# A bidirectional LSTM and a decoder LSTM on one core: cell state, gates and tanh in PSUM in the late stretches, and another prologue

## The chip, the core and the metric

The kernel runs on one core of a Trainium2 chip. The metric is the device time of one execution in microseconds (us). The engines are TensorE (PE, its weight loads shown as PEld), VectorE (DVE), ScalarE (ACT), GpSimd (POOL) and SyncE (SP). Each takes its own instructions in order and waits on semaphores.

## The reference, cut to what matters

```
idx = clip(x[..., None] + arange(-4, 5), 0, 50256)          # x: [16, 512] token ids
h   = einsum('btkh,ohk->bto', emb[idx], W) + b              # [16, 512, 64]
z   = layernorm(h)
h_fwd, h_bwd = lstm(z, Wf, Uf, bf), lstm(z, Wb, Ub, bb, reverse=True)   # last states, H = 128
dec = lstm(repeat(concat(h_fwd, h_bwd), 512), Wd, Ud, bd)   # all 512 states
h   = h + dec @ Wo + bo
h   = h + moe_top2_of_6(layernorm(h))
# lstm step: i, f, g, o = split(z + h @ U); c = f * c + i * g; h = o * tanh(c)
```

So there are 512 steps of two independent recurrences (forward and backward), and then 512 steps of one more recurrence. The batch is 16, so a step's vectors are 128 x 16.

## The kernel before, in words

The kernel is `tower`, one block with an instruction stream for each engine. Tokens come in 64 chunks of 128 rows (8 time steps x 16). Products in float32 are made of three float16 products (hi x hi, hi x lo, lo x hi), so each h is kept as `hhi` and `hlo`, each weight as `hi` and `lo`.

**One LSTM step** of direction d is this chain. PE adds 12 products of h into `z_igo` and `z_f` (`recur`, L530; 8 with `hhi`, then, after a wait for `hlo`, the forget gate's and three more). ACT takes the forget gate's sigmoid into `gf` (L365), the sigmoid and tanh of i and g (L367, L368) and the sigmoid of o (L376). DVE multiplies `gf` by c (`forget`, L875), makes the new c in one scan (`cell`, L883), ACT takes tanh(c) into `tc` (`act_cell`, L380), DVE makes `hhi` (L888) and the same product in float32, `h32` (L890) (`hidden`), and `hlo` = `h32` - `hhi` (`low`, L895). `gf`, `tc`, `h32` and `cs` (c) lie in SBUF; in the decoder c alone lies in PSUM, as `c_dec` in the bank `z_f_b` (L145).

**Four stages.** (1) The prologue (`for j in range(-LEAD, 0)` on each engine, L336, L452, L647, L863) embeds the first six chunks, three from each end: gather of rows by POOL (L280, L314), transposes of the float32 rows by PE (L589, L592), their hi part by ACT (L396 to L402), their lo part by DVE (L816), 15 products with the convolution's weights (L604), then `hx`, bn_stats, bn_aggr, `ve`, `rstd` (POOL, L306), `xn` and its transpose (L582, L416). It also splits the LSTM's weights (L463, L869). (2) `pair` (L426, L431, L609, L924): 32 blocks of 8 steps of both directions, 28 of them in a hardware loop. The two directions take turns, and the embedding of the chunks still missing is written out between the half steps: half step h of eight calls `embed(h, ...)` on each engine. On DVE the order is `hidden` of one direction, `front` of the other (`forget`, the first one's `low`, `cell`, `embed`); the loop begins with `hidden` of direction 0. (3) `pair_apart` (L442, L633, L934): 32 blocks of 8 steps with no embedding. DVE's order in a step is forget, cell (forward), forget, cell (backward), hidden, low (forward), hidden, low (backward). (4) `chunk` (L484, L701, L976): 64 blocks of 8 decoder steps. Between its steps lie the output projection, the second layernorm, the router and the six experts of the chunks before; s in what follows is the step within the block. ACT's `relu2` (L482) takes part of the experts' second layer at s = 7, DVE's `fx` (L990) the normalised row at s = 2.

The order around each wait is written out by hand. These lines of stage 4 say what stands ahead of tanh(c) on ACT at s = 7, and what stands between the scan and `hidden` on DVE at s = 0 (L489 to L493, L1000 to L1004, L1017 to L1021):

```
if first and s == 7:
    relu2(i - 1, 0)
    relu2(i - 1, 1)
if steps:
    act_cell(0, c_dec, dat, ddc, i * STEPS + s + 1)

if s == 0:
    if first:
        dve.wait_ge(f_proj, i)
    route(i - 1, 4)
    v.tensor_scalar(pr[:], ex[:], exr[:], None, ALU.mult)
```

## Time and profile before

| | |
|---|---|
| median of 3 runs | 1823.07 us (1823.03 to 1824.31) |
| the profiled execution | 1825.34 us, its span 1823.5 us |
| busy | PE 85%, PEld 71%, DVE 79%, ACT 61%, POOL 14% |
| PE clock granted | 0.77 of full speed on average in the prologue, 0.5 (1.2 of 2.4 GHz) in all the rest |

A share of busy time is an average over the four stages. A PE that counts as busy need not be what the others wait for: its rows are pipelined, and the ends of them are modelled. The start times of the rows in a timeline say more: the distance from one instruction to the next one that depends on it is what a recurrence is made of.

### The profile page before, as it was taken

To read this page: it belongs to the slowest core of one execution; us is meant where nothing else is said; L and a number is where in the kernel's file an instruction comes from. 1 tells how busy PE (TensorE), PEld (TensorE's weight loads), DVE (VectorE), ACT (ScalarE), POOL (GpSimd) and SP (SyncE) were. 2 spreads that over 40 slices of the span, in tenths; PEclk is the share of its full clock that TensorE was granted. 3 is DMA by queue.
4 is the path that set the end of the run, shared out by engine and by line. 5 is a ranking of instruction groups with operands and counts; after the bars stand their busy time and mean duration, and the time that the engine had idled before them with its cause. 6 is when DMAs were issued, how large, how long until landed. Compare 5 with 4: busy or idle time off the path is not lost.

```text
span 1823.5 us, 78427 instructions
## 1 busy us (share of the span) xinstructions
PE 1555.4 (85%) x25216; PEld 1297.9 (71%) x25216; DVE 1446.0 (79%) x9964; ACT 1111.0 (61%) x8726; POOL 256.2 (14%) x341
## 2 busy tenths in 40 slices
PE   5999999999877777777768888888888888888887
PEld 4888888888666666666656777777777777777775
DVE  5999999999788888888876777777777777777776
ACT  4777777777677777777754444444545444445443
POOL 3222222222000000000001111111111111111111
PEclk7555555555555555555555555555555555555555
DMA  3111111111000000000000000000000000000000
GB/s 112 40 39 40 45 39 39 41 44 33 3 1 0 0 0 0 0 0 0 0 1 3 2 3 2 2 3 2 2 3 2 3 2 2 3 2 3 2 2 4
DMA packets 17737, 23.81 MB, mean 13 GB/s; under 512 B 12709, under 2 KB 12710, under 8 KB 17702
## 3 DMA queue, kind: packets, MB, share of 16 engines
q0 software_dynamic: 5120, 18.88, 3.7%
q1 hardware_dynamic: 12582, 4.50, 1.0%
...
q14 instruction: 17, 0.14, 0.0%
...
## 4 chain that ended last, share of the span: by engine, by line
DVE 36%; issue 32%; PE 14%; ACT 9%; POOL 8%; DVEq 1%; DMA 0%; POOLq 0%; ACTq 0%
PE z_igo_f L521 7%; DVE csf L883 6%; POOL ex L349 6%; DVE csb L883 5%; DVE gfcf L875 5%; DVE hhif L888 4%; DVE rT_lo L816 4%; PE z_f_f L521 3%; ACT gff L365 3%; DVE gfcb L875 3%; DVE h32b L890 3%; ACT tcf L380 2%; PE z_igo_b L521 2%; POOL rstd L347 2%; DVE h32f L890 1%
## 5 line engine op out<-in xcount | busy, mean ns | idle before, releaser
L521 PEld LDWEIGHTS z_igo_f<-hhif,hi 128*128 128x128 f16 x3072 | 222.8, 105 | 315.9 <-DVE hhif L888 301.0
L521 PE MATMUL z_igo_f<-hhif,hi 128*128 128x16 f16 x3072 | 311.5, 182 | 144.1 <-DVE hhif L888 136.1
L365 ACT ACTIVATE gff<-z_f_f 128x16 f32<-128x16 f32 x1024 | 186.3, 182 | 373.1 <-PE z_f_f L521 369.3
L521 PE MATMUL z_igo_f<-hhif,lo 128*128 128x16 f16 x3072 | 288.4, 175 | 0.0
L521 PE MATMUL z_igo_f<-hlof,hi 128*128 128x16 f16 x3072 | 233.9, 175 | 0.0
L521 PEld LDWEIGHTS z_igo_f<-hhif,lo 128*128 128x128 f16 x3072 | 231.2, 109 | 0.0
L888 DVE SCALAR_TENSOR_TENSOR hhif<-gof,tcf 128x16 f16<-128x16 f32 x1024 | 176.9, 173 | 57.6 <-ACT tcf L380 25.9
L875 DVE TENSOR_TENSOR gfcf<-gff,z_f_b 128x16 f32<-128x16 f32 x512 | 87.5, 171 | 144.4 <-ACT gff L365 136.2
L895 DVE TENSOR_TENSOR hlof<-h32f,hhif 128x16 f16<-128x16 f32 x1024 | 179.4, 175 | 26.2
L376 ACT ACTIVATE gof<-z_igo_f 128x16 f32<-128x16 f32 x1024 | 196.6, 192 | 0.0
L521 PE MATMUL z_f_f<-hlof,hi 128*128 128x16 f16 x1024 | 195.9, 191 | 0.0
L367 ACT ACTIVATE gif<-z_igo_f 128x16 f32<-128x16 f32 x1024 | 188.6, 184 | 0.0
L368 ACT ACTIVATE gfcf<-z_igo_f 128x16 f32<-128x16 f32 x1024 | 185.1, 181 | 0.0
L521 PE MATMUL z_f_f<-hhif,hi 128*128 128x16 f16 x1024 | 178.6, 174 | 0.0
L521 PE MATMUL z_f_f<-hhif,lo 128*128 128x16 f16 x1024 | 178.5, 174 | 0.0
L890 DVE SCALAR_TENSOR_TENSOR h32f<-gof,tcf 128x16 f32<-128x16 f32 x1024 | 172.8, 169 | 0.0
L521 PEld LDWEIGHTS z_igo_f<-hlof,hi 128*128 128x128 f16 x3072 | 171.9, 108 | 0.0
L380 ACT ACTIVATE tcf<-z_f_b 128x16 f32<-128x16 f32 x512 | 95.6, 187 | 122.5 <-DVE z_f_b L883 122.5
L349 POOL TENSOR_TENSOR ex<-ebase,dl 128x8 f32<-128x8 f32 x64 | 105.4, 1647 | 446.6 <-DVE dl L995 446.6
L521 PE MATMUL z_igo_b<-hhib,hi 128*128 128x16 f16 x1536 | 151.5, 179 | 2.9 <-DVE hhib L888 0.2
L380 ACT ACTIVATE tcb<-csb 128x16 f32<-128x16 f32 x512 | 111.1, 217 | 68.9 <-DVE csb L883 38.9
L521 PE MATMUL pB<-fxT,w 128*128 128x128 f32 x512 | 149.2, 448 | 4.1 <-ACT fxT L501 0.4
...
## 6 DMA issues: line engine op xcount, KB each, us to landing
...
rows<-in_table,idx_c POOLq DMA_INDIRECT x62, 3.6
...
```

The costliest lines, as they stand in the source:

```text
L349: nc.gpsimd.tensor_tensor(ex[:], ebase[:], dl[:], ALU.pow).then_inc(f_ex, 1)
L365: a.activation(gf[d][:], z_f[d][:, k * B:(k + 1) * B], ACT.Sigmoid, scale=1 / S).then_inc(af_, 1)
L367: a.activation(gi[d][:, :, 1], z[:, 0:B], ACT.Sigmoid, scale=1 / S)
L368: a.activation(gfc[d][:, :, 0], z[:, B:2 * B], ACT.Tanh, scale=1 / S).then_inc(ai_, 1)
L376: nc.scalar.activation(go[d][:], z[:, 2 * B:3 * B], ACT.Sigmoid, scale=1 / S).then_inc(ao_, 1)
L380: nc.scalar.activation(tc[d][:], c_[:, :, 1], ACT.Tanh).then_inc(at_, 1)
L521: return nc.tensor.matmul(o, l, r, start=start, stop=True, skip_group_check=True)
L875: v.tensor_tensor(gfc[d][:, :, 1], gf[d][:], c_[:, :, 1], ALU.mult).then_inc(dp_, 1)
L883: v.tensor_tensor_scan(c_.rearrange("p b k -> p (b k)"), gi[d][:].rearrange("p b k -> p (b k)"), gfc[d][:].rearrange("p b k -> p (b k)"), ...
L888: v.scalar_tensor_tensor(out=hhi[d][:, s, :], in0=go[d][:], scalar=HS, in1=tc[d][:], op0=ALU.mult, op1=ALU.mult).then_inc(dhi_, 1)
L890: v.scalar_tensor_tensor(out=h32[d][:], in0=go[d][:], scalar=HS, in1=tc[d][:], op0=ALU.mult, op1=ALU.mult).then_inc(dh_, 1)
L895: v.tensor_tensor(hlo[d][:, s, :], h32[d][:], hhi[d][:, s, :], ALU.subtract).then_inc(dlo_, 1)
```

## The change

In stages 3 and 4 the four vectors c, tanh(c), `h32` and `gf` of a direction move to PSUM (stage 3: bank `pA` for forward, `pB` for backward; stage 4: bank `z_f_b`). After `hidden` DVE copies c back to `cs` in SBUF, and `forget` reads it there. Stage 2 keeps its buffers in SBUF.

```
+        def cell_bank(x):
+            return (x[:, 0:2 * B].rearrange("p (b k) -> p b k", k=2), x[:, 2 * B:3 * B], x[:, 3 * B:4 * B], x[:, 4 * B:5 * B])
+        own = [(cs[d][:], tc[d][:], h32[d][:], gf[d][:]) for d in range(2)]
+        late = [cell_bank(pA), cell_bank(pB)]
+        decode = [cell_bank(z_f[1])]
-            a.activation(gf[d][:], z_f[d][:, k * B:(k + 1) * B], ACT.Sigmoid, scale=1 / S).then_inc(af_, 1)
+            a.activation(home[d][3], z_f[d][:, k * B:(k + 1) * B], ACT.Sigmoid, scale=1 / S).then_inc(af_, 1)
-            nc.scalar.activation(tc[d][:], c_[:, :, 1], ACT.Tanh).then_inc(at_, 1)
+            nc.scalar.activation(t_, c_[:, :, 1], ACT.Tanh).then_inc(at_, 1)
-                v.tensor_tensor(gfc[d][:, :, 1], gf[d][:], c_[:, :, 1], ALU.mult).then_inc(dp_, 1)
+                v.tensor_tensor(gfc[d][:, :, 1], home[d][3], cs[d][:, :, 1], ALU.mult).then_inc(dp_, 1)
+            def keep(d, home):
+                v.tensor_copy(cs[d][:, :, 1], home[d][0][:, :, 1])
...
             def pair_apart(i):
...
-                        hidden(d, s, at[d], dhi[d], dh[d], n)
-                        low(d, s, dh[d], dlo[d], n + d)
+                        hidden(d, s, late, at[d], dhi[d], dh[d], n)
+                        keep(d, late)
+                        low(d, s, late, dh[d], dlo[d], n + d)
```

Stage 4 calls `hidden`, `keep`, `low` in the same way with `decode`. There one `relu2` moves behind tanh(c) at s = 7, and at s = 0 the residual `y1` moves ahead of `hidden` and `pr` behind `low`:

```
                     if first and s == 7:
                         relu2(i - 1, 0)
-                        relu2(i - 1, 1)
...
                         if s == 7:
+                            relu2(i - 1, 1)
                             relu2(i - 1, 2)
...
+                        if s == 0:
+                            dve.wait_ge(f_proj, i)
+                            if second:
+                                dve.wait_ge(f_yres, i - 1)
+                            v.scalar_tensor_tensor(out=y1[:], in0=pA[:, 0:D], scalar=1 / S, ...
...
+                    if second and s == 0:
+                        route(i - 1, 4)
+                        v.tensor_scalar(pr[:], ex[:], exr[:], None, ALU.mult).then_inc(f_route[3], 1)
+                    if first and s == 0:
+                        dve.wait_ge(f_y1, i)
+                        v.bn_stats(st[:], y1[:]).then_inc(f_st, 1)
```

In stage 2 the embedding is laid over the half steps in another way. PE: transposes at h = 0, 1, 2, 4, 5 (were 0 to 4), and the 15 products of the convolution at h = 6 and 7, 8 and 7 of them (were 5 each at 5, 6, 7). ACT: the first hi part at h = 2 (was 5). DVE: lo parts of 128 columns at h = 2, 3, 6, 7 and the 64-row one at h = 5 (were at 3, 5, 6 and one of 256 columns at 7). DVE's loop now begins with `hidden` of direction 1:

```
-                    if t:
-                        dve.wait_ge(e_hi4, c + 2 * SEED)
-                        low_rows(q, slice(4 * P, 5 * P), pB[0:D, 0:P], D, e_r4, SEED)
+                        low_rows(q, slice(P, 2 * P), pA[:, P:2 * P], P, e_lo, SEED)
...
-                        low_rows(q, slice(2 * P, 4 * P), pA[:, 2 * P:4 * P], P, e_split, SEED)
+                        low_rows(q, slice(3 * P, 4 * P), pA[:, 3 * P:4 * P], P, e_split, SEED)
...
-                for k in range(2 * STEPS):
-                    s, d = divmod(k, 2)
-                    hidden(d, s, at[d], dhi[d], dh[d], i + s + 1)
+                for k in range(1, 2 * STEPS):
+                    hide(i, k)
                     if k < 2 * STEPS - 1:
                         front(i, k + 1, *now)
-                    elif after:
-                        front(i + STEPS, 0, *after)
+                if after:
+                    front(i + STEPS, 0, *after)
+                    hide(i + STEPS, 0)
+                    front(i + STEPS, 1, *after)
```

The prologue is new. `rows` has six buffers, and POOL issues all six gathers as soon as the indices are there (its constants `ident`, `bpart`, `identb` come ahead of them); SP holds the decoder's weights back until the last gather has landed. Each chunk's transposes go to one of two pairs of banks, ACT takes the hi part of 512 columns in one instruction, DVE the lo part of 512 columns in one, the products run one chunk behind, and each turn splits one of the four LSTM weights. The core of it, DVE's:

```
+            def lead(j):
+                q = j % 2
+                if j >= -4:
+                    dve.wait_ge(e_conv, SEED * (j + 5))
...
+                    v.scalar_tensor_tensor(out=hx[:], in0=pB[:, 2 * P:2 * P + D], scalar=1 / (SX * SW), in1=convb[:], ...
+                dve.wait_ge(e_hi4, SEED * (j + 7))
+                low_rows(q, slice(4 * P, 5 * P), lead_t4[q][0:D, 0:P], D, e_r4, SEED)
...
+                dve.wait_ge(e_hi, SEED * (j + 7))
+                low_rows(q, slice(0, 4 * P), lead_t[q][:], P, e_split, SEED)
...
+                if j >= 2 - LEAD:
+                    k = (UF, UB, WF, WB)[j + LEAD - 2]
+                    dve.wait_ge(s_whi, j + LEAD - 1)
+                    prep(v.scalar_tensor_tensor(out=lo[:, k, :], in0=raw[:, k, :], ...
+                if j >= -4:
+                    dve.wait_ge(e_rstd, SEED * (j + 5))
+                    v.tensor_scalar(xn32[:], hx[:], mv[:, 0:1], rstd[:], ALU.subtract, ALU.mult)
```

## Rows read from the trace of the kernel before

**Rows 1.** Busy time by stage; columns: time, busy (count) by engine, PE clock, DMA

```profile
0.00:37.40 37.40, 16.48 (x160) 12.06 (x161) 18.62 (x73) 13.56 (x42) 16.36 (x41) 0.77 0.46 128
37.40:502.20 464.80, 457.62 (x8927) 384.38 (x8926) 418.76 (x3168) 360.11 (x2929) 99.48 (x172) 0.50 0.13 36
502.20:945.20 443.00, 343.40 (x7702) 290.56 (x7701) 364.04 (x2567) 309.62 (x2560) 0.00 (x0) 0.50 0.00 0
945.20:1823.50 878.30, 737.88 (x8435) 610.88 (x8435) 644.54 (x4159) 427.73 (x3196) 140.34 (x128) 0.50 0.01 3
```

**Rows 2.** Timeline of stage 2, DVE alone; columns: start us, duration us, what

```profile
200.10 0.18 DVE L888 SCALAR_TENSOR_TENSOR hhif<-gof,tcf 128x16 f16<-128x16 f32 x1 [0.21 <-ACT tcf L380]
...
200.28 0.17 DVE L875 TENSOR_TENSOR gfcb<-gfb,csb 128x16 f32<-128x16 f32 x1
...
200.99 0.17 DVE L888 SCALAR_TENSOR_TENSOR hhib<-gob,tcb 128x16 f16<-128x16 f32 x1
```

**Rows 3.** Timeline of stage 2 where DVE's loop turns

```profile
197.85 0.22 DVE L831 SCALAR_TENSOR_TENSOR hx<-pB,convb 128x64 f32<-128x64 f32 x1
...
198.32 0.18 DVE L888 SCALAR_TENSOR_TENSOR hhif<-gof,tcf 128x16 f16<-128x16 f32 x1 [0.25 <-ACT tcf L380]
```

**Rows 4.** Timeline of stage 3, one step, DVE and ACT

```profile
700.33 0.16 DVE L888 SCALAR_TENSOR_TENSOR hhif<-gof,tcf 128x16 f16<-128x16 f32 x1
...
701.46 0.18 ACT L365 ACTIVATE gfb<-z_f_b 128x16 f32<-128x16 f32 x1
...
701.77 0.22 ACT L380 ACTIVATE tcf<-csf 128x16 f32<-128x16 f32 x1
...
701.90 0.22 DVE L883 TENSOR_TENSOR_SCAN csb<-gib,gfcb 128x32 f32<-128x32 f32 x1
...
702.04 0.16 DVE L888 SCALAR_TENSOR_TENSOR hhif<-gof,tcf 128x16 f16<-128x16 f32 x1
```

**Rows 5.** Timeline of stage 4 at s = 2

```profile
1298.69 0.55 POOL L347 TENSOR_TENSOR rstd<-ve,halfneg 128x1 f32<-128x1 f32 x1 [4.29 <-DVE ve L1047]
...
1299.27 0.32 DVE L990 TENSOR_SCALAR fx<-y,mv,rstd 128x64 f32<-128x64 f32 x1
1299.38 0.18 ACT L380 ACTIVATE tcf<-z_f_b 128x16 f32<-128x16 f32 x1 [0.27 <-DVE z_f_b L883]
...
1299.60 0.18 DVE L888 SCALAR_TENSOR_TENSOR hhif<-gof,tcf 128x16 f16<-128x16 f32 x1
```

**Rows 6.** Groups by line and shape, whole span; count | busy us, mean ns | idle before

```profile
L380 ACT ACTIVATE tcf<-csf 128x16 f32<-128x16 f32 x512 | 110.9, 217 | 56.6 <-DVE csf L883 49.4
L380 ACT ACTIVATE tcf<-z_f_b 128x16 f32<-128x16 f32 x512 | 95.6, 187 | 122.5 <-DVE z_f_b L883 122.5
...
L883 DVE TENSOR_TENSOR_SCAN z_f_b<-gif,gfcf 128x32 f32<-128x32 f32 x512 | 119.0, 232 | 17.6
L883 DVE TENSOR_TENSOR_SCAN csf<-gif,gfcf 128x32 f32<-128x32 f32 x512 | 114.0, 223 | 12.8
...
L875 DVE TENSOR_TENSOR gfcf<-gff,csf 128x16 f32<-128x16 f32 x512 | 88.7, 173 | 35.5 <-ACT gff L365 7.8
...
L875 DVE TENSOR_TENSOR gfcf<-gff,z_f_b 128x16 f32<-128x16 f32 x512 | 87.5, 171 | 144.4 <-ACT gff L365 136.2
```

**Rows 7.** Timeline of stage 4 at s = 7

```profile
1307.36 0.64 ACT L482 ACTIVATE g<-z_igo_b,b 128x128 f32<-128x128 f32 x2
1307.49 0.23 DVE L883 TENSOR_TENSOR_SCAN z_f_b<-gif,gfcf 128x32 f32<-128x32 f32 x1
...
1307.86 0.21 ACT L380 ACTIVATE tcf<-z_f_b 128x16 f32<-128x16 f32 x1
```

**Rows 8.** Timeline of the prologue: the first transpose and two chunks' hx

```profile
7.87 0.66 PE L592 MATMUL pA<-ident,rows 128*128 128x128 f32 x2 [7.87 <-DMA rows<-in_table,idx]
...
26.21 0.22 DVE L831 SCALAR_TENSOR_TENSOR hx<-pB,convb 128x64 f32<-128x64 f32 x1
...
30.66 0.22 DVE L831 SCALAR_TENSOR_TENSOR hx<-pB,convb 128x64 f32<-128x64 f32 x1
```

More of the change, by code:

```diff
@@ L87, in tower @@
         idx = sb("idx", [P, NCH], I32)
-        rows = sb("rows", [P, 2, GK])
+        rows = sb("rows", [P, LEAD, GK])
         idx_c = sb("idx_c", [P, 2], I32)
@@ L165, in tower @@
         s_prep = sem("s_prep")
-        s_rows = [sem("s_rows0"), sem("s_rows1")]
+        s_rows = [sem(f"s_rows{k}") for k in range(LEAD)]
         s_cw = sem("s_cw")
@@ L292, in _ @@
             nc.gpsimd.memset(ones[:], 1.0).then_inc(s_const, 1)
+            gather(4)
+            gather(5)
+            pool.wait_ge(s_const, 7)
             def wait_apart(count, n):
@@ L644, in pair_apart, with products, lead @@
                         seed_input(d, r, 1 - half, col)
+            def products(q, last_, dst):
+                for m, k in PRODUCTS:
+                    rows_k = D if m == NK - 1 else P
+                    last = mm(dst, (rT_hi[:, q, :], rT_hi[:, q, :], rT_lo[:, q, :])[k][0:rows_k, m * P:(m + 1) * P],
+                              (cw_hi, cw_lo, cw_hi)[k][0:rows_k, m, :], start=(m, k) == (0, 0))
+                last.then_inc(last_, SEED)
+            def lead(j):
+                q = j % 2
+                buf = lead_row[j + LEAD]
+                pe.wait_ge(s_rows[buf], 16)
+                if j >= 2 - LEAD:
+                    pe.wait_ge(e_split, SEED * (j + 5))
+                nc.tensor.transpose(lead_t4[q][0:D, 0:P], rows[:, buf, (NK - 1) * P:GK], ident[:]).then_inc(e_t4, SEED)
+                for m in range(NK - 1):
+                    tr = nc.tensor.transpose(lead_t[q][:, m * P:(m + 1) * P], rows[:, buf, m * P:(m + 1) * P], ident[:])
+                tr.then_inc(e_tr, SEED)
+                if j >= 1 - LEAD:
+                    pe.wait_ge(e_split, SEED * (j + 6))
+                    if j >= -4:
+                        pe.wait_ge(e_hx, SEED * (j + 5))
+                    products(1 - q, e_conv, pB[:, 2 * P:2 * P + D])
+                if j >= -3:
+                    pe.wait_ge(e_xn, SEED * (j + 4))
+                    if j > -3:
+                        pe.wait_ge(e_xT, SEED * (j + 3))
+                    nc.tensor.transpose(lead_x[:, 0:P // 2].bitcast(F16), xn[:], ident16[:]).then_inc(e_xnT, SEED)
             pe.wait_ge(s_const, 2)
             for j in range(-LEAD, 0):
-                if j == -4:
+                if j == 1 - LEAD:
                     pe.wait_ge(s_col, 5)
@@ L658, in _ @@
                     pe.wait_ge(s_const, 4)
-                for h in range(8):
-                    embed(h, j // 2, j % 2, True, j >= -5, j >= -3)
+                    pe.wait_ge(s_bpart, 3)
+                lead(j)
             pe.wait_ge(s_prep, PREP)
-            pe.wait_ge(s_bpart, 3)
             pe.wait_ge(s_const, 7)
+            pe.wait_ge(e_split, SEED * LEAD)
+            pe.wait_ge(e_xT, SEED * 2)
             for d in range(2):
@@ L869, in _ @@
                     prep(v.scalar_tensor_tensor(out=lo[:, k, :], in0=raw[:, k, :], scalar=S / HS if k in (UF, UB) else S, in1=hi[:, k, :],
                                                 op0=ALU.mult, op1=ALU.subtract), False)
+                if j >= -4:
+                    dve.wait_ge(e_rstd, SEED * (j + 5))
+                    v.tensor_scalar(xn32[:], hx[:], mv[:, 0:1], rstd[:], ALU.subtract, ALU.mult).then_inc(e_xn32, SEED)
+            for j in range(-LEAD, 0):
+                lead(j)
@@ L950, in _ @@
                 pair(T // 2 - (4 - k) * STEPS, tail[k], tail[k + 1])
-            low(1, STEPS - 1, dh[1], dlo[1], T // 2 + 1)
+            low(1, STEPS - 1, own, dh[1], dlo[1], T // 2 + 1)
+            dve.wait_ge(e_xT, SEED * NCH)
             with dve.Fori(T // 2, T, STEPS) as i:
@@ L1017, in chunk @@
                     if steps:
-                        if s == 0 and first and not second:
-                            dve.wait_ge(f_proj, i)
-                        hidden(0, s, dat, ddhi, ddh, n)
-                        low(0, s, ddh, ddlo, n)
+                        hidden(0, s, decode, dat, ddhi, ddh, n)
+                        keep(0, decode)
+                        low(0, s, decode, ddh, ddlo, n)
+                    if second and s == 0:
[4 more added lines that the diff above has]
+                        v.bn_stats(st[:], y1[:]).then_inc(f_st, 1)
                     if second and s == 0:
```

209 lines of the change are left out of this document (129 added, 80 removed).

## The prediction

> **What bounds the kernel now.** The first view to read is the busy time by stage [rows 1], cut where the first scan of a stage starts. Prologue 37.4 us, stage 2 464.8 us, stage 3 443.0 us, stage 4 878.3 us. PE is busy for 98% of stage 2, yet it is not what the others wait for there, and the timelines show it.
>
> Stage 2 [rows 2]: `hhif` starts at 200.10, the other direction's `forget` at 200.28 and its `hhib` at 200.99. `forget` of one direction stands on DVE behind `hhi` and `h32` of the other (two starts, 0.09 each). So there is a ring on DVE and ACT alone: hhi f, h32 f, forget b, scan b, tanh b, hhi b, 0.89 us for a half step. PE is no part of it. 512 half steps of 0.89 are 455.7 us; 9.1 of the 464.8 are above the ring. Part of that is where DVE's loop turns [rows 3]: from `hx` to `hhif` are 0.47 us, and DVE is idle for 0.25 of them.
>
> Stage 3 [rows 4]: a step is 1.71 us (700.33 to 702.04), and 256 of them are 437.8 of 443.0 us. Here `hhif` (702.04) starts 0.14 after the backward scan (701.90), as soon as DVE has taken the scan in. The tanh it needs was started at 701.77 and ends at 701.99. So both things hold the step: the forward chain of its own, and a ring through both directions: hhi f, low f, hhi b, low b, PE, gf b (701.46), forget b, scan b, hhi f. Only one ACT instruction lies on that ring, the sigmoid into `gf`.
>
> Stage 4 has one recurrence and nothing that takes turns with it: 878.3 us over 512 steps and the tail, 1.715 a step with the tail in it. Its chain holds two ACT instructions whose output moves, `gf` and `tc`. Two places are not plain chain. At s = 7 two `relu2` stand ahead of tanh(c) [rows 7]. At s = 2 `fx` stands between the scan and `hidden`, and waits for POOL's `rstd`: that ends at 1299.24, `fx` starts at 1299.27, `hhif` at 1299.60, which is just when its tanh (1299.38 + 0.18) is there as well [rows 5].
>
> **What the change costs and saves, part by part.** Minus is faster.
>
> *c in PSUM, read by tanh.* The decoder does it already, so its price is in the trace: 187 against 217 ns [rows 6], and tanh start to hhi start is 0.22 [rows 5] against 0.27 [rows 4]. It is new in stage 3 alone, and there it is on the chain of the forward direction, not on the ring. What ends the step next is the ring, so I give it 0.
>
> *ACT writing `gf` and tanh(c) to PSUM.* No row shows an ACT instruction with its output in PSUM. One bound is the read side of ACT: 0.03 of duration [rows 6], 0.05 by the distance of starts [rows 4, 5]. The other is a loss as large as DVE's own for a write to PSUM: 232 against 223 ns for the scan [rows 6], 0.009. I take a saving of 0.03 for each write, since the nearest row is the same instruction's on the same engine. Stage 3: one on the ring, 256 x 0.03 = -7.7 us. Stage 4: two on the chain, 0.06 a step. The Trainium skill says so too, but gives no figure for a write ("ScalarE: Activation LUTs", step by step: PSUM is the lower-latency destination of the two). Its figure is for the source ("VectorE: DVE Perf Modes", the TRN2 errata: 224 cycles from SBUF, 172 from PSUM at 1.2 GHz, 0.043 us), where the trace has 0.030.
>
> *DVE reading `tc`, `gf`, `h32` from PSUM.* The nearest row is `forget`, which reads c in SBUF in stages 2 and 3 and in PSUM in stage 4: 173 and 171 ns [rows 6]. So 0. `h32` written to PSUM: +0.009 as the scan. Here the skill speaks against the change: the same section has VectorE pay 58 cycles from SBUF and 120 from PSUM at 0.96 GHz. That is an estimate of 0.065 us an instruction; the trace does not agree, as the two `forget` rows differ by -0.002. It is a rival below.
>
> *The copy back, `keep`.* One more DVE instruction a step and direction. It stands between `h32` and `low`, where DVE waits for `h32` to be written: the write takes 0.17 and more, a start every 0.09 [rows 2] lets `keep` in at +0.09 and `low` at +0.18. Cost 0. Without that cover, if the copy holds DVE for 0.14 as a scan does [rows 4], `low` is 0.03 late. Nobody waits for `keep` itself: `forget` comes most of a step later.
>
> *Stage 4, sum.* A step gains 0.06 - 0.009 = 0.051. Steps 2 and 3 of each eight I count as gaining nothing. `fx` can't come earlier, since `rstd` is late already and `hidden` stands behind it, and PE's work that hangs on `fx` (a transpose, then the router's products) then holds up the next step's products. Six steps x 0.051 x 64 = -19.6 us. *One `relu2` behind tanh(c):* two of them take 1307.86 - 1307.36 = 0.50 us [rows 7]; with one, ACT is free at 1307.61, before the scan ends (1307.72), and tanh starts about 0.10 sooner: 64 x 0.10 = -6.4. The moved `relu2` delays g2, which PE wants only in the next block's s = 0. *`y1` and `pr` trade places:* each is one instruction between scan and `hidden`, both behind the wait for the projection: 0. Stage 4 together -26.0.
>
> *Stage 2.* PE's new order (8 products in one half step instead of 5) stays off the ring as long as `gf` is there before the slot that `forget` has behind `h32`; I expect that it is. ACT's earlier hi part takes a place that is empty now. DVE's lo parts are as many columns, cut more evenly, but it has more waits. The loop's turn moves from behind `hx` to behind `bn_stats`, which needs less of DVE ahead of it: of the 0.25 idle [rows 3] I expect 0.05 back, 28 x 0.05 = -1.4. Bounds: -9.1, all that is above the ring, and +4 (two more late starts of 0.07 in each of 28 blocks).
>
> *Prologue.* It ends at 37.4; its first transpose starts at 7.87, and a turn takes 4.45 us (26.21 to 30.66) [rows 8], of which PE, ACT and DVE each fill less than half: DVE is busy for 18.6 us in all, PE 16.5, ACT 13.6 [rows 1]. The turns wait for each other's ends. With gathers ahead, two pairs of banks and products a chunk behind, the fullest engine sets the pace: 7.9 + 18.6 = 26.5 us if DVE never waits after the first gather. The six gathers now share the DMA engines with the weights, and the split weights must still be there. I take 28: -9.4 us; bounds -11 and -6.
>
> **Sum:** -9.4 - 1.4 - 7.7 - 26.0 = -44.5. The profiled execution took 1825.3 us (span 1823.5), 2.3 above the median, so 1780.8 there and 1778.5 for the median.
>
> **The rivals.**
> *A. The writes save nothing* (ACT hides where it writes). For it: no row has one. Against: its reads do differ. Then stage 3 gives 0 and stage 4 -6.4 + 512 x 0.009 = -1.8; with prologue and stage 2: -12.6, 1810.5 us.
> *B. `keep` is in the way.* `low` 0.03 late: 512 x 0.03 in stage 4, and twice 256 x 0.03 in stage 3, where both lows are on the ring: +30.7, 1809 us. Against: the starts of 0.09 in rows 2 are of two-input instructions no shorter than a copy.
> *C. DVE pays for its operands in PSUM; slower.* The place is `hidden` and `low` in stage 4 (two reads on the chain a step), and `hidden`, `low` and `forget` in both directions' parts of the ring in stage 3 (about four). That is 512 x 2 + 256 x 4 = 2048 times a price p. It eats the 44.5 us from p = 0.022 on. At 0.05, what ACT gains by PSUM turned round, it is +102 - 44.5: 1881 us. Against it stand the two `forget` rows. By the skill's 0.065 it would be +133 - 44.5, 1912 us, an estimate.
> *D. The new prologue gains little*, because the six gathers and the weights fill the DMA queues: +5, 1783 us. It is inside the range of the forecast.
>
> **How the numbers follow.** A measurement of this kernel can tell about 0.2% (3.6 us) from no change. Forecast 0.71 (with D), A 0.12, B 0.08, C 0.07, something smaller that cancels 0.02. The likeliest is 1778.5. Its own range is 1750 to 1795: below, writes that save 0.05 each (stage 3 -12.8, stage 4 -41.3 with six steps and `relu2`), prologue -11, stage 2 -9, which would be 1749; above, writes of 0.015. The range given reaches to A and B: 1750 to 1811. Faster 0.90, same 0.03, slower 0.07.
>
> **What would show it.** In the changed profile: tanh into PSUM at about 0.157 us (0.187 now) and the forget gate's sigmoid 0.03 shorter than its 0.18; `low` as far behind `hhi` as before, with `keep` between; stage 3 at 1.68 a step, with `hhif` still 0.14 behind the backward scan; stage 4 with plain steps 0.05 shorter and s = 2 and 3 near the old length, tanh(c) at s = 7 no longer late; first scan near 28 us; half steps of stage 2 at 0.89 still. It is wrong if ACT's durations do not fall, if DVE's rise with an operand in PSUM, or if stage 2 changes by more than its 9 us.

## The result and the profile after

The changed kernel takes 1808.55 us (median of four runs, 1808.14 to 1808.8) where the kernel before takes 1823.21: a ratio of 0.9918 [0.9906, 0.993], 14.7 us faster. Forecast were 44.5. Stage by stage it is a story of one term that was right, one of about six tenths of its size, one that came to nothing and one with the wrong sign. The stages below are read from one profiled execution of each kernel, with spans of 1823.5 and 1806.6 us; they add up to -16.9, since the profiled execution before took 2.3 us more than its median.

The busy time of the changed kernel, cut where the first scan of each stage starts; the columns are those of [rows 1]:

```profile
0.00:28.40 28.40, 15.18 (x156) 12.04 (x156) 14.81 (x62) 12.53 (x36) 16.36 (x37) 0.81 0.55 158
28.40:501.90 473.50, 459.25 (x8932) 380.89 (x8932) 435.64 (x3225) 360.15 (x2931) 100.46 (x173) 0.50 0.13 36
501.90:944.50 442.60, 340.43 (x7695) 288.68 (x7693) 373.36 (x3079) 291.25 (x2559) 0.00 (x0) 0.50 0.00 0
944.50:1806.60 862.10, 732.71 (x8435) 610.40 (x8435) 655.29 (x4671) 430.00 (x3196) 140.51 (x128) 0.50 0.01 3
```

| stage | before | after | difference | forecast |
|---|---|---|---|---|
| 1, prologue | 37.45 | 28.37 | -9.1 | -9.4 |
| 2, both directions and the embedding | 464.8 | 473.5 | +8.7 | -1.4 |
| 3, both directions alone | 442.9 | 442.6 | -0.35 | -7.7 |
| 4, decode with its feed-forward part | 878.3 | 862.1 | -16.2 | -26.0 |

TensorE's granted clock is 0.50, the lower of its two levels (1.2 GHz), in stages 2 to 4 before and after, so the clock explains none of it.

**Prologue.** Two chunks' `hx` in the timeline, against [rows 8]: a turn of the prologue takes 3.05 us instead of 4.45. The row between them is DVE's longest wait in it.

```profile
21.06 0.22 DVE L956 SCALAR_TENSOR_TENSOR hx<-pB,convb 128x64 f32<-128x64 f32 x1 [0.32 <-DVE xn L981]
...
23.67 0.31 DVE L981 TENSOR_SCALAR xn<-hx,mv,rstd 128x64 f32<-128x64 f32 x1 [0.52 <-POOL rstd L331]
...
24.11 0.22 DVE L956 SCALAR_TENSOR_TENSOR hx<-pB,convb 128x64 f32<-128x64 f32 x1
```

**Groups by line and shape**, count | busy us, mean ns | idle before, against [rows 6]. z_f_b, pA and pB stand for the PSUM banks that now hold the gate, c, tanh(c) and h32:

```profile
L989 DVE TENSOR_TENSOR gfcf<-z_f_b,csf 128x16 f32<-128x16 f32 x512 | 89.5, 175 | 147.1 <-ACT z_f_b L390 133.3
...
L1004 DVE SCALAR_TENSOR_TENSOR hhif<-gof,z_f_b 128x16 f16<-128x16 f32 x512 | 86.5, 169 | 22.7 <-ACT z_f_b L406 2.8
...
L390 ACT ACTIVATE z_f_b<-z_f_f 128x16 f32<-128x16 f32 x512 | 86.0, 168 | 247.7 <-PE z_f_f L569 245.9
L406 ACT ACTIVATE z_f_b<-z_f_b 128x16 f32<-128x16 f32 x512 | 86.0, 168 | 117.2 <-DVE z_f_b L998 117.0
...
L406 ACT ACTIVATE tcf<-csf 128x16 f32<-128x16 f32 x256 | 55.4, 216 | 42.3 <-DVE csf L998 28.6
...
L390 ACT ACTIVATE gff<-z_f_f 128x16 f32<-128x16 f32 x256 | 46.2, 180 | 10.0 <-PE z_f_f L569 9.9
...
L989 DVE TENSOR_TENSOR gfcf<-gff,csf 128x16 f32<-128x16 f32 x256 | 43.7, 171 | 6.0 <-ACT gff L390 1.0
```

In stage 4 tanh(c) takes 168 ns with its output in PSUM. The 187 of [rows 6] is a mean over all steps, with 213 at s = 7 behind the two `relu2`; in plain steps it took 183, as the forget gate's sigmoid did. Both are at 168 now, so each fell by 15 ns where 30 were expected. VectorE pays next to nothing for its PSUM operands: `forget` 175 against 171, `hhi` 169.

**Stage 2, around h = 6.** Timeline of the changed kernel (start, duration, engine and line):

```profile
180.97 0.18 DVE L1004 SCALAR_TENSOR_TENSOR hhif<-gof,tcf 128x16 f16<-128x16 f32 x1
...
181.20 0.19 PE L569 MATMUL z_igo_f<-hhif,hi 128*128 128x16 f16 x1
...
181.60 0.28 DVE L898 SCALAR_TENSOR_TENSOR rT_lo<-pB,rT_hi 64x128 f16<-64x128 f32 x1
...
181.86 0.17 DVE L1004 SCALAR_TENSOR_TENSOR hhib<-gob,tcb 128x16 f16<-128x16 f32 x1
...
181.94 0.23 PE L569 MATMUL pB<-cw_hi,rT_hi 128*128 128x64 f16 x1
...
182.31 0.24 PE L569 MATMUL pB<-cw_lo,rT_hi 128*128 128x64 f16 x1
182.36 0.20 PE L569 MATMUL z_igo_b<-hhib,hi 128*128 128x16 f16 x1
...
182.78 0.18 DVE L1004 SCALAR_TENSOR_TENSOR hhif<-gof,tcf 128x16 f16<-128x16 f32 x1
182.81 0.18 ACT L390 ACTIVATE gfb<-z_f_b 128x16 f32<-128x16 f32 x1
182.87 0.17 DVE L1006 SCALAR_TENSOR_TENSOR h32f<-gof,tcf 128x16 f32<-128x16 f32 x1
...
183.00 0.24 PE L569 MATMUL pB<-cw_hi,rT_lo 128*128 128x64 f16 x1
183.03 0.18 DVE L989 TENSOR_TENSOR gfcb<-gfb,csb 128x16 f32<-128x16 f32 x1
...
183.17 0.23 PE L569 MATMUL pB<-cw_hi,rT_hi 64*128 64x64 f16 x1
...
183.27 0.24 PE L569 MATMUL pB<-cw_hi,rT_lo 64*128 64x64 f16 x1
...
183.44 0.20 PE L569 MATMUL z_igo_f<-hhif,hi 128*128 128x16 f16 x1
...
183.85 0.17 DVE L1006 SCALAR_TENSOR_TENSOR h32b<-gob,tcb 128x16 f32<-128x16 f32 x1
...
183.89 0.18 ACT L390 ACTIVATE gff<-z_f_f 128x16 f32<-128x16 f32 x1 [0.16 <-PE z_f_f L569]
...
184.11 0.17 DVE L989 TENSOR_TENSOR gfcf<-gff,csf 128x16 f32<-128x16 f32 x1
```

Read it from the top. The eight convolution products of this half step (`pB<-cw`) wait for VectorE's 64-row lo part (181.60 + 0.28). It is no operand of theirs, for they belong to the chunk before; but it reads the bank `pB`, into which they write, and PE's code waits for that read (`e_r4`). They start at 181.94, 0.05 apart, and the products of `hhib`, which stand behind them in PE's queue, start at 182.36. That is 0.50 after `hhib`, where an undisturbed half step just before has 0.23 (180.97 to 181.20). Seven more products follow in the next half step, and there it is 0.66 (182.78 to 183.44). The last three of the seven have 64 rows and not 128, and from 183.00 to 183.17 and from 183.27 to 183.44 PE takes 0.17 for one start and not 0.05. The kernel before has these two gaps as well, but five products around them and not seven. So the next `gf` comes at 183.89, 1.08 after the last one. Over blocks 5 to 26, from scan to scan, the half steps are 0.89, and three in each half of a block are longer: 0.934, 0.967, 1.079 in the first, 0.921, 0.929, 1.079 in the second. PE has entered the ring.

**Stage 3, a step and the loop's turn.** Timeline of the changed kernel, against [rows 4]; the last three lines are a step with DVE's loop turn in it:

```profile
651.03 0.17 ACT L390 ACTIVATE pB<-z_f_b 128x16 f32<-128x16 f32 x1
...
651.19 0.18 ACT L393 ACTIVATE gfcb<-z_igo_b 128x16 f32<-128x16 f32 x1
651.23 0.17 DVE L989 TENSOR_TENSOR gfcb<-pB,csb 128x16 f32<-128x16 f32 x1
...
651.47 0.23 DVE L998 TENSOR_TENSOR_SCAN pB<-gib,gfcb 128x32 f32<-128x32 f32 x1
651.61 0.16 DVE L1004 SCALAR_TENSOR_TENSOR hhif<-gof,pA 128x16 f16<-128x16 f32 x1
...
652.26 0.17 DVE L1015 TENSOR_TENSOR hlob<-pB,hhib 128x16 f16<-128x16 f32 x1
652.35 0.17 ACT L390 ACTIVATE pA<-z_f_f 128x16 f32<-128x16 f32 x1 [0.44 <-PE z_f_f L569]
...
652.74 0.17 DVE L989 TENSOR_TENSOR gfcf<-pA,csf 128x16 f32<-128x16 f32 x1 [0.30 <-ACT pA L390]
```

The backward scan starts 0.44 after the forget gate's sigmoid, as before (701.46 and 701.90 in [rows 4]), though that sigmoid is shorter. The scan needs ACT's third gate as well, which ends at 651.37; on `forget` alone it could start 0.21 behind it, as in stage 4, and it starts 0.24 behind. Over the plain steps of the stage the scan starts 0.101 behind the end of the third gate, before and after, while its distance to `forget` went from 0.228 to 0.24. A plain step is 1.700 instead of 1.710. The last of each block is 1.867 instead of 1.759: the gate is there at 652.52, and `forget` starts at 652.74. The first of the next block is shorter, 1.667 instead of 1.713.

### The profile page after: what moved, and what is told of

Read it like the earlier page. It is cut to its first block, busy times and chain, and to the rows that moved or that the text cites. A ratio compares the mean times of both kernels' runs of the same rounds, so it can differ in the third digit from the quotient of the medians.

```text
span 1806.6 us, 79381 instructions
## 1 busy us (share of the span) xinstructions
PE 1547.6 (86%) x25216; PEld 1292.0 (72%) x25216; DVE 1479.1 (82%) x11034; ACT 1093.9 (61%) x8720; POOL 257.3 (14%) x337
## 4 chain that ended last, share of the span: by engine, by line
issue 30%; PE 28%; DVE 25%; POOL 8%; ACT 6%; DVEq 1%; DMA 0%; POOLq 0%
PE z_igo_f L569 11%; POOL ex L374 6%; PE z_f_f L569 5%; PE z_igo_b L569 5%; DVE gfcf L989 4%; PE pB L569 3%; DVE pA L998 3%; DVE pB L998 3%; DVE hhif L1004 3%; ACT pA L390 2%; PE pA L641 2%; POOL rstd L372 2%; DVE gfcb L989 2%; DVE csf L998 1%; DVE csb L998 1%
## 5 line engine op out<-in xcount | busy, mean ns | idle before, releaser
L390 ACT ACTIVATE z_f_b<-z_f_f 128x16 f32<-128x16 f32 x512 | 86.0, 168 | 247.7 <-PE z_f_f L569 245.9
L989 DVE TENSOR_TENSOR gfcf<-z_f_b,csf 128x16 f32<-128x16 f32 x512 | 89.5, 175 | 147.1 <-ACT z_f_b L390 133.3
L406 ACT ACTIVATE z_f_b<-z_f_b 128x16 f32<-128x16 f32 x512 | 86.0, 168 | 117.2 <-DVE z_f_b L998 117.0
L569 PE MATMUL z_igo_b<-hhib,lo 128*128 128x16 f16 x1536 | 143.8, 174 | 0.0
L372 POOL TENSOR_TENSOR rstd<-ve,halfneg 128x1 f32<-128x1 f32 x64 | 35.0, 547 | 748.3 <-DVE ve L1175 748.3
L998 DVE TENSOR_TENSOR_SCAN z_f_b<-gif,gfcf 128x32 f32<-128x32 f32 x512 | 118.8, 232 | 17.6
L569 PEld LDWEIGHTS z_igo_b<-hhib,hi 128*128 128x128 f16 x1536 | 119.2, 106 | 14.9 <-DVE hhib L1004 11.8
```

The source lines that it names most:

```text
L372: nc.gpsimd.tensor_tensor(rstd[:], ve[:], halfneg[:], ALU.pow).then_inc(f_rstd, 1)
L390: a.activation(home[d][3], z_f[d][:, k * B:(k + 1) * B], ACT.Sigmoid, scale=1 / S).then_inc(af_, 1)
L406: nc.scalar.activation(t_, c_[:, :, 1], ACT.Tanh).then_inc(at_, 1)
L569: return nc.tensor.matmul(o, l, r, start=start, stop=True, skip_group_check=True)
L989: v.tensor_tensor(gfc[d][:, :, 1], home[d][3], cs[d][:, :, 1], ALU.mult).then_inc(dp_, 1)
L998: v.tensor_tensor_scan(c_.rearrange("p b k -> p (b k)"), gi[d][:].rearrange("p b k -> p (b k)"), gfc[d][:].rearrange("p b k -> p (b k)"), ...
```

## The experiments

Each is an edit of the changed kernel. Stages are measured from the starts of their first scans; "first scan" is the prologue. The time of 1, 4 and 12 is a median of repeated runs, that of the others one run; the kernel before took 1824.2 to 1825.8 on these chips.

| kernel | first scan | stage 2 | stage 3 | stage 4 | time |
|---|---|---|---|---|---|
| changed | 28.37 | 473.5 | 442.6 | 862.1 | 1808.55 |
| 1 old embed placement | 28.30 | 460.6 | 442.5 | 862.2 | 1795.07 |
| 2 old loop turn | 28.04 | 480.0 | 442.6 | 862.3 | 1814.71 |
| 3 lo part earlier | 28.38 | 465.4 | 442.6 | 862.2 | 1800.48 |
| 4 products 3, 6, 6 | 28.49 | 462.5 | 442.6 | 862.2 | 1797.66 |
| 5 exs later | 27.67 | 473.5 | 442.6 | 863.9 | 1809.44 |
| 6 stage 3 unrolled | 28.61 | 473.2 | 440.6 | 862.0 | 1806.19 |
| 7 gf in SBUF | 28.14 | 473.3 | 441.7 | 867.8 | 1812.71 |
| 8 relu2 ahead | 28.35 | 473.8 | 442.6 | 867.8 | 1814.33 |
| 9 exs apart | 28.07 | 473.5 | 442.6 | 861.7 | 1807.69 |
| 10 no keep | 27.93 | 474.0 | 442.7 | 866.2 | 1812.56 |
| 11 tanh(c) in SBUF | 28.12 | 473.7 | 445.1 | 869.1 | 1817.83 |
| 12 combination | 28.52 | 460.4 | 440.5 | 858.1 | 1789.29 |

**1. The old placing of the embedding.** PE, ACT and DVE have the embedding's work in the half steps of before; the loop's turn stays changed.

```
-                if c and h >= 6:
-                    if h == 6:
+                if c and h >= 5:
+                    if h == 5:
...
-                    for m, k in PRODUCTS[(h - 6) * 8:(h - 5) * 8]:
+                    for m, k in PRODUCTS[(h - 5) * 5:(h - 4) * 5]:
...
+                        dve.wait_ge(e_hi, c + SEED + SEED // 2)
+                        low_rows(q, slice(0, P), pA[:, 0:P], P, e_lo, SEED // 2)
...
```

> The changed kernel with the embedding of stage 2 placed over the half steps as in the kernel before, on PE, ACT and DVE; the new turn of DVE's loop stays. Stage 2 is measured from the first scan to the last one's successor: 464.8 us before, 473.5 after. Theory P (PE's products, 15 in two half steps, hold the ring up): the four late half steps of each block go, stage 2 falls by 14 to 16 us to about 458 to 460, and the whole kernel to about 1794. Rival W (the new waits and the new turn on DVE cost the time, not where PE works): stage 2 stays above 468 and the kernel above 1803.

Stage 2 fell by 13.0 us, to 460.6: 4.3 less than the kernel before. The median is 1795.07, a ratio of 0.9835 [0.9819, 0.9852] to the kernel before. So the new placing costs 13.0. Stage 2 of this kernel differs from the kernel before in the turn of DVE's loop alone, apart from the first chunks, which come from the new prologue: under the old placing the moved turn gives 4.3. The theory's 458 to 460 was missed by a little, and its rival (above 468) fell.

**2. The old loop turn.** The turn of DVE's loop in stage 2 goes back behind `hx`.

```
-                for k in range(1, 2 * STEPS):
+                for k in range(2 * STEPS):
                     hide(i, k)
                     if k < 2 * STEPS - 1:
                         front(i, k + 1, *now)
-                if after:
-                    front(i + STEPS, 0, *after)
-                    hide(i + STEPS, 0)
-                    front(i + STEPS, 1, *after)
+                    elif after:
+                        front(i + STEPS, 0, *after)
...
```

> The changed kernel with DVE's loop of stage 2 beginning with hidden of direction 0 again, as before. If the move of the turn took away the 0.22 us at the turn, that comes back, 28 x 0.22 = 6 us, and stage 2 goes from 473.5 to about 479. If it did nothing by itself, stage 2 stays within 1 us of 473.5.

Stage 2 grew by 6.4 us, and the half step behind the turn went from 0.896 to 1.114, the 1.113 of the kernel before. Under the new placing the moved turn is worth 0.22 a block, where the prediction had 0.05.

**3. The 64-row lo part one half step earlier**, so that PE's products find `pB` read; PE's eight and seven stay. DVE's `xn32` takes the place that comes free, h = 5 and not 4.

```
+                if h == 4 and t:
+                    dve.wait_ge(e_hi4, c + 2 * SEED)
...
+                    low_rows(q, slice(4 * P, 5 * P), pB[0:D, 0:P], D, e_r4, SEED)
+                if h == 5 and n:
...
```

> The changed kernel with DVE's 64-row lo part at h = 4 instead of 5, and xn32 at h = 5 instead of 4. PE's eight products at h = 6 wait for that lo part (their first starts 0.06 after it ends). Theory P: PE's own work in the two half steps is too long, the wait is a small part, stage 2 falls by 2 to 5 us only. Rival R (PE is late because it waits for that lo part): stage 2 falls by about 0.15 x 2 x 29 = 8.7 us or more, to 465 or less.

Stage 2 fell by 8.1 us, so it is the rival (8.7) that nearly holds and not the theory (2 to 5). The timeline of this kernel, the same half steps:

```profile
177.57 0.28 DVE L898 SCALAR_TENSOR_TENSOR rT_lo<-pB,rT_hi 64x128 f16<-64x128 f32 x1
...
178.61 0.24 PE L569 MATMUL pB<-cw_hi,rT_hi 128*128 128x64 f16 x1
...
178.71 0.18 DVE L1004 SCALAR_TENSOR_TENSOR hhib<-gob,tcb 128x16 f16<-128x16 f32 x1
...
179.04 0.20 PE L569 MATMUL z_igo_b<-hhib,hi 128*128 128x16 f16 x1
```

The products start ahead of `hhib` now, and its own follow 0.33 behind it, not 0.50. The three long half steps add up to 2.82 instead of 2.98.

**4. The same, and the fifteen products as 3, 6 and 6.**

```
-                    for m, k in PRODUCTS[(h - 6) * 8:(h - 5) * 8]:
+                    for m, k in PRODUCTS[(0, 3, 9, 15)[h - 5]:(0, 3, 9, 15)[h - 4]]:
...
```

> As e3_low4_early, and PE's 15 products at h = 5, 6 and 7 as 3, 6 and 6 instead of 8 and 7 at h = 6 and 7. Theory P: no half step has more PE work than 0.89 us, so all half steps are near 0.89; stage 2 falls to 457 to 460 us, and the kernel to about 1794. Rival R: no more than in e3_low4_early.

Stage 2 is 462.5, 11.0 below the changed kernel; the median is 1797.66, a ratio of 0.9851 [0.9834, 0.9867]. The loss thus has two parts: the wait for the lo part (8.1), and the bunching of the products (2.9 more). The forecast of 457 to 460 was missed: the half step with the 64-row products still takes 0.953. The 2.0 us that are left to experiment 1 are not explained.

**5. exs behind `hlo` at s = 7 of the decode stage**, with the reciprocal behind it.

```
-                        if s == 7:
-                            dve.wait_ge(f_ex, i)
-                            v.tensor_reduce(exs[:], ex[:], mybir.AxisListType.X, ALU.add).then_inc(f_exs, 1)
...
                         if s == 7:
+                            dve.wait_ge(f_ex, i)
+                            v.tensor_reduce(exs[:], ex[:], mybir.AxisListType.X, ALU.add).then_inc(f_exs, 1)
                             dve.wait_ge(f_exs, i)
                             v.reciprocal(exr[:], exs[:]).then_inc(f_route[2], 1)
```

> The changed kernel with the sum exs at s = 7 of stage 4 behind hidden and low on DVE instead of ahead of them. Theory: tanh(c) is on time at s = 7 since relu2 moved, but hidden still starts 0.08 us late because it stands behind exs, which waits for POOL's power; so stage 4 falls by 64 x 0.07 = 4.5 us (s = 7 from 1.702 to 1.634), the kernel to about 1804. Rival: it is late for another reason (the second relu2 or PE), and stage 4 stays within 1 us.

Neither the theory nor the rival came true: the step got longer, 1.734 instead of 1.703, and stage 4 with it, by 1.8 us. The changed kernel at s = 7, ACT and DVE's timeline:

```profile
1128.26 0.17 ACT L406 ACTIVATE z_f_b<-z_f_b 128x16 f32<-128x16 f32 x1
```

```profile
1127.99 0.23 DVE L998 TENSOR_TENSOR_SCAN z_f_b<-gif,gfcf 128x32 f32<-128x32 f32 x1
...
1128.46 0.16 DVE L1135 TENSOR_REDUCE exs<-ex 128x1 f32<-128x8 f32 x1
1128.54 0.16 DVE L1004 SCALAR_TENSOR_TENSOR hhif<-gof,z_f_b 128x16 f16<-128x16 f32 x1
...
1128.91 0.15 DVE L1178 RECIPROCAL exr<-exs 128x1 f32<-128x1 f32 x1
1129.48 0.17 DVE L989 TENSOR_TENSOR gfcf<-z_f_b,csf 128x16 f32<-128x16 f32 x1 [0.42 <-ACT z_f_b L390]
```

and the kernel of this experiment:

```profile
1127.45 0.23 DVE L998 TENSOR_TENSOR_SCAN z_f_b<-gif,gfcf 128x32 f32<-128x32 f32 x1
...
1127.92 0.17 DVE L1004 SCALAR_TENSOR_TENSOR hhif<-gof,z_f_b 128x16 f16<-128x16 f32 x1
...
1128.30 0.15 DVE L1175 TENSOR_REDUCE exs<-ex 128x1 f32<-128x8 f32 x1
1128.49 0.16 DVE L1177 RECIPROCAL exr<-exs 128x1 f32<-128x1 f32 x1
1128.98 0.17 DVE L989 TENSOR_TENSOR gfcf<-z_f_b,csf 128x16 f32<-128x16 f32 x1 [0.33 <-ACT z_f_b L390]
```

`hhi` is on time here, 0.47 behind the scan and not 0.55. But the reciprocal waits for exs and stands ahead of the loop's turn, and the next `forget` comes 1.06 behind `hhi`, where the changed kernel has 0.94. The delay only moved.

**6. Stage 3's loop on DVE turns half as often.**

```
-            with dve.Fori(T // 2, T, STEPS) as i:
+            with dve.Fori(T // 2, T, 2 * STEPS) as i:
                 pair_apart(i)
+                pair_apart(i + STEPS)
```

> The changed kernel with two blocks in a turn of DVE's loop of stage 3 (16 turns, not 32); the other engines' loops stay. A plain step is 1.70 us there, the step at the turn 1.83. Theory: the branch of DVE's loop, between the last low and the next forget, takes longer than that gap now; half the turns, so 16 x 0.13 = 2.1 us less in stage 3 (442.6 to 440.5). Rival: another engine's turn or the start of a block (the seeds on PE) makes the step late; stage 3 stays within 0.5 us.

Stage 3 is 2.0 us shorter for 16 turns fewer, 0.13 a turn, as forecast. It fits what a turn adds in the changed kernel: the long step is 0.167 over a plain one and the step behind it 0.033 under.

**7. The forget gate in SBUF in the late stages.**

```
-        late = [cell_bank(pA), cell_bank(pB)]
-        decode = [cell_bank(z_f[1])]
+        late = [cell_bank(b)[0:3] + (gf[d][:],) for d, b in enumerate((pA, pB))]
+        decode = [cell_bank(z_f[1])[0:3] + (gf[0][:],)]
```

> The changed kernel with gf in SBUF again, in stages 3 and 4; c, tanh(c) and h32 stay in PSUM. Theory: a write of ACT to PSUM saves 0.015 us and no more (168 against 183 ns), and that is what the plain steps show: stage 4 gains 64 x 6 x 0.015 = 5.8 us in length, stage 3, whose ring has just this one write, 256 x 0.015 = 3.8. Rival: the saving of the plain step (0.032 in stage 4) is from DVE's side, and neither stage changes by more than 1 us.

Stage 4 is 5.7 us longer, a plain step 1.652 and not 1.633. In stage 3 the expectation fell: it is no longer but 0.9 shorter. The tenth kernel has the same stage 3 and took 442.7 for it, so the 0.9 did not come again, and no gain or loss from the gate's home is shown there. The plain steps tell why: `forget` starts 0.225 ahead of the scan in both kernels and not 0.24, and the scan still starts 0.101 behind the third gate.

**8. Both `relu2` ahead of tanh(c) at s = 7.**

```
                         relu2(i - 1, 0)
+                        relu2(i - 1, 1)
```

> The changed kernel with both relu2 ahead of tanh(c) at s = 7 again. The move took the step at s = 7 from 1.792 to 1.702 us, 0.03 of it by the writes. Theory: what relu2 cost was hidden behind exs for the greater part (exs would hold hidden up anyway), so stage 4 is 64 x 0.06 = 3.8 us longer. Rival: the move is worth the whole 0.127 that the step was late before, 8.1 us.

Stage 4 is 5.6 us longer, between the theory (3.8) and the rival (8.1), and s = 7 takes 1.792 instead of 1.703. The prediction had 6.4 for the moved `relu2`. The kernel before took 1.794, so with both `relu2` ahead the writes to PSUM gain 0.002 at s = 7 and not their share of a plain step.

**9. exs behind `hlo`, the reciprocal in the next block's s = 0.**

```
                     if second and s == 0:
-                        route(i - 1, 4)
-                        v.tensor_scalar(pr[:], ex[:], exr[:], None, ALU.mult).then_inc(f_route[3], 1)
+                        dve.wait_ge(f_exs, i - 1)
+                        v.reciprocal(exr[:], exs[:]).then_inc(f_route[2], 1)
...
```

> Edit against the changed kernel, decode stage only: at s=7 the sum of the exponentials (exs) moves from ahead of hhi to behind the hlo of its step, and the reciprocal moves from there to the next block's s=0, behind its hlo and ahead of bn_stats and pr. Nothing else moves. Theory: exs ahead of hhi (0.468, for 0.078) makes hhi late at s=7, and with both exs and the reciprocal behind hlo (the fifth experiment) DVE's loop turn came 0.2 late instead, so that the next forget started 0.04 late. With exs alone behind hlo, the turn's first instruction comes no later than in the changed kernel, where the reciprocal stood there, and hhi is on time: the step s=7 takes 1.64 instead of 1.703, stage 4 is 64 x 0.065 = 4.2 us shorter, some 858.0, and s=0 stays at 1.634. Rival: the turn itself (branch to the next forget) sets s=7 whatever lies in front, and the step stays at 1.70, stage 4 at 862. Second rival: pr, one reciprocal later at s=0, delays the forget of s=1, and s=0 takes 1.65 to 1.70.

Both the theory and the second rival came true. The step s = 7 takes 1.633, and s = 0 takes 1.696; the stage gains 0.5. DVE's timeline of this kernel at s = 0:

```profile
1315.37 0.15 DVE L1153 RECIPROCAL exr<-exs 128x1 f32<-128x1 f32 x1
...
1315.89 0.17 DVE L1161 MAX8 p<-pr 128x8 f32<-128x8 f32 x1
1316.01 0.18 DVE L989 TENSOR_TENSOR gfcf<-z_f_b,csf 128x16 f32<-128x16 f32 x1
```

The maximum waits for the product with the reciprocal, and the `forget` of s = 1 stands behind it.

**10. No copy of c back to SBUF in the decode stage** (and the gate in SBUF, as in 7).

```
-                v.tensor_tensor(gfc[d][:, :, 1], home[d][3], cs[d][:, :, 1], ALU.mult).then_inc(dp_, 1)
+                v.tensor_tensor(gfc[d][:, :, 1], home[d][3], (home if home is decode else own)[d][0][:, :, 1], ALU.mult).then_inc(dp_, 1)
...
-                        keep(0, decode)
```

> Edit: gf goes to SBUF in the late stages as in the seventh experiment, and in the decode stage the copy of c back to SBUF (keep) is gone: forget reads c in PSUM, where the scan left it. Stages 1 to 3 are those of the seventh experiment. Theory of the prediction: keep costs nothing, since DVE has an idle stretch between h32 and hlo (hlo waits for h32's result, some 0.21 behind its start), and a forget that reads PSUM costs no more than one that reads SBUF (within 0.01): stage 4 is within 1.0 us of the seventh experiment's 867.8. Rival: keep, started 0.08 behind h32, holds hlo or the write of h32 back by 0.02 to 0.04 in each step, and without it stage 4 is 512 x 0.02 = 10 to 20 us shorter. Rival of DVE's operands: c read from PSUM makes forget some 0.03 to 0.06 longer, and stage 4 is 15 to 30 us longer.

Stage 4 is 1.7 us shorter than that of 7, 0.005 in a plain step (1.647 against 1.652). It is a little more than the 1.0 of the theory and far from the rival's 10 to 20. From `h32` to `hlo` it takes 0.206 without the copy and 0.207 with it, so the copy holds nothing up; the 0.005 lies between `gf` and the scan (0.422 against 0.427), where `forget` now reads c in PSUM, as in the kernel before.

**11. tanh(c) in SBUF in the late stages.**

```
-        late = [cell_bank(pA), cell_bank(pB)]
-        decode = [cell_bank(z_f[1])]
+        late = [(b[0], tc[d][:], b[2], b[3]) for d, b in enumerate((cell_bank(pA), cell_bank(pB)))]
+        decode = [(cell_bank(z_f[1])[0], tc[0][:]) + cell_bank(z_f[1])[2:]]
```

> Edit: tanh(c) goes to SBUF in the late stages again, as it did before the change; gf, h32 and c stay in PSUM. Theory from the seventh experiment (gf back in SBUF made stage 4 5.7 us longer, 0.015 a step at the steps that the ring sets): the write of tanh(c) is worth the same, the way from tanh to hhi goes from 0.201 to 0.216, and stage 4 is 4.5 to 7 us longer (867 to 869). In stage 3, where the write of gf lies off the ring (the scan waits for the third gate) and the one of tanh(c) lies on it, stage 3 is 256 x 0.015 = 3 to 5 us longer, 445.5 to 447.5. Rival: the whole of stage 3's gain of 0.01 a step came from something else (the placing of the instructions), and stage 3 stays at 442.6 within 0.5 us.

Stage 4 is 7.0 us longer and stage 3 2.5, just under the 3 expected. The groups show the write's price by itself: the same tanh, source in PSUM, 184 ns where the changed kernel has 168.

```profile
L406 ACT ACTIVATE tcf<-z_f_b 128x16 f32<-128x16 f32 x512 | 94.3, 184 | 117.6 <-DVE z_f_b L998 117.3
```

**12. The combination**: 1, 6, and 9 with the maximum moved on to s = 1.

```
...
                         if s == 1:
+                            if second:
+                                route(i - 1, 5, apart=True)
+                                v.max(p8[:], pr[:]).then_inc(f_route[4], 1)
                             wait_apart(f_st, i)
...
```

> Edit against the changed kernel, three parts: stage 2 has the embed work placed as in the kernel before, with the changed loop turn (the first experiment); stage 3's loop on DVE turns half as often (the sixth); at s=7 of the decode stage exs goes behind hlo and the reciprocal to the next s=0 (the ninth), where now the maximum of the products (max) moves on to s=1, ahead of bn_aggr, so that it no longer stands in front of the forget of s=1. Theory: the parts are on different stretches of one chain and add up: stage 2 is 460.6 (-13.0), stage 3 440.6 (-2.0), and in stage 4 both s=7 and s=0 take 1.633, 64 x 0.068 = 4.3 less than the changed kernel, 857.8; sum -19.3, a median of 1789 (bounds 1787 to 1791.5). Rival: max ahead of bn_aggr and pd makes hhi of s=1 late, and the 0.06 that s=0 had lost comes back there: stage 4 stays at 861.5 to 862 and the median is 1793.

The median is 1789.29 (1788.69 to 1789.34), a ratio of 0.9798 [0.9784, 0.9811] to the kernel before, measured on the same chip as 1825.79. Stage 2 is 460.4, stage 3 440.5, stage 4 858.1 with s = 7 and s = 0 both at 1.634. The parts add up (19.3 us less than the changed kernel, as forecast), and this kernel is faster than both the kernel before and the changed one.

## Why the prediction was right or wrong

Between the two profiled executions 27.6 us of the forecast are missing (-44.5 against -16.9): 10.1 in stage 2, 7.4 in stage 3, 9.8 in stage 4 and 0.3 in the prologue. The forecast's own range, 1750 to 1795, was missed. That 1808.55 lies within the wider one, to 1811, is luck: it was widened for rivals A and B, and neither happened.

**Prologue: the number right** (-9.1, forecast -9.4), **the reason only in part.** The step "the fullest engine sets the pace" was not tested by itself, and the trace is against DVE being that engine all the time: in the turn shown it is busy for 2.40 of 3.05 us, and waits 0.52 for POOL's `rstd`. The sum 7.9 + 18.6 took DVE's busy time from the kernel before; in the new prologue it is 14.8. So that it came out near 28 is in part luck.

**Stage 2: the wrong step.** "PE's new order (8 products in one half step instead of 5) stays off the ring as long as `gf` is there before the slot that `forget` has behind `h32`; I expect that it is." It is not. In the trace `h32f` starts at 182.87, its slot ends 0.09 later at 182.96, and `gf` of the other direction ends at 182.99; `forget` starts at 183.03, 0.07 late. In the next half step the slot ends at 183.94 (183.85 + 0.09), `gf` at 184.07, and `forget` starts at 184.11, 0.17 late. The prediction looked at how many products there are and not at when they may start: the bank that they write is read by the 64-row lo part, which the change had moved from h = 3 to h = 5, to just ahead of them. 8 products of 0.05 then stand in front of the recurrence's own. Experiment 3 took that wait away and got 8.1 us; experiment 4 thinned the products and got 2.9 more; experiment 1 got the whole 13.0. The other term, the loop's turn, was too small: 6.4 us (experiment 2), not 1.4, since it was read from 0.25 of idle time and not from what the half step behind the turn takes, 1.113 against 0.89. The two do not add up by themselves (+13.0 - 6.4 = +6.6, measured +8.7), because the turn's worth depends on the placing: it is 4.3 under the old one (experiment 1 against the kernel before) and 6.4 under the new one, and 13.0 - 4.3 = 8.7. Where the 2.1 between them come from stays open.

**Stage 3: the ring was drawn wrong.** "Only one ACT instruction lies on that ring, the sigmoid into `gf`." The scan that follows waits for `forget` and for ACT's third gate, two instructions behind `gf` in ACT's queue, and the third gate sets it: from `gf` to the scan are 0.44 before and after. An earlier `forget` (0.24 ahead of the scan, where 0.21 would do) gains nothing. Experiments 7 and 10 put the gate back into SBUF, `forget` came 0.011 to 0.016 later against the start of `gf`, and the scan stayed 0.44 behind it. The wait for the third gate is an instruction of its own in stage 3, and the scan starts 0.101 behind the gate's end; in stage 4, where one semaphore counts both, it is 0.069. No experiment tried one semaphore in stage 3.

So the term "256 x 0.03" measured nothing. A plain step fell by 0.010, 2.7 us in all: `hhi` of the backward direction comes 0.368 behind the forward one and not 0.373, and the next `gf` 0.747 behind that and not 0.752. Putting tanh(c) back into SBUF (experiment 11) costs 0.006 in a plain step and 2.5 us in all; c in PSUM was not tried by itself. The loop's turn ate the gain: with the long step and the short one behind it, a turn adds 0.136 where it added 0.053, 32 times, 2.7 us. Experiment 6 recovered 2.0 by halving the turns. From the last `hlo` to the branch it takes 0.086 as before, so the copy back, which stands ahead of that `hlo`, is not seen to lengthen the turn; the 0.10 lie behind the branch, from whose end to DVE's next instruction there are 0.23 instead of 0.13. Why is not known, and no experiment aimed at it.

**Stage 4: the mechanism right, a term too large** (-16.2, forecast -26.0). The term "I take a saving of 0.03 for each write" is the one that failed: a plain step fell by 0.031, where 0.051 was forecast. Cut by the starts of its instructions, means over the plain steps:

| from, to | before | after |
|---|---|---|
| `gf`, scan | 0.422 | 0.410 |
| scan, tanh(c) | 0.266 | 0.266 |
| tanh(c), `hhi` | 0.216 | 0.201 |
| `hhi`, next `gf` | 0.760 | 0.756 |

So the write of the gate gave 0.012, that of tanh(c) 0.015, and 0.004 came between `hhi` and the next `gf`. The gate's write by itself is worth 0.017 (0.427 in experiment 7), but `forget` gives 0.005 of it back since it reads the copy of c and no longer c in PSUM (experiment 10). With tanh(c) back in SBUF (experiment 11) it takes 0.216 to `hhi` again, and 0.009 more behind it. In sum: five steps x 0.031 x 64 = 9.9, and s = 7 adds 0.091 x 64 = 5.8. That s = 2 and 3 gain nothing was right (1.679 and 1.694, 1.680 and 1.693 before). The moved `relu2` was worth 5.6, forecast 6.4. The 0.051 that the forecast also had for s = 7 did not come on top: with both `relu2` ahead the writes gain 0.002 there (experiment 8), and with one moved, tanh(c) is on time there, and exs then stands in the way for 0.08. `keep` at nothing held: from `h32` to `hlo` are 0.203 before and 0.207 after, and 0.206 without the copy, so the 0.004 go with `h32`'s own write (173 against 169 ns). `y1` and `pr` at nothing held too: s = 0 takes 1.634, as s = 1 does.

**The rivals.** None of the four happened. A fell by experiments 7 and 11, which put the writes back and made stage 4 5.7 and 7.0 us longer; its 1810.5 is nearer to the measured time than the forecast only in its sum. B fell by experiment 10, C by the groups: `forget` reading PSUM 175 ns and 171 otherwise, `hhi` 169. D fell by the prologue's 28.4. The Trainium skill ("VectorE: DVE Perf Modes", the TRN2 errata) gives VectorE 58 cycles from SBUF and 120 from PSUM at 0.96 GHz, an estimate of 0.065 us for a PSUM operand; no group here shows it. What the Trainium skill says of ScalarE's destination ("ScalarE: Activation LUTs", step by step), that PSUM is the lower-latency one, is borne out: 168 against 184 ns for the gate (experiment 7) and for tanh(c) (experiment 11).
